# Where the loops' semaphores are raised and cleared in a fused scan and expert kernel

**Profiler page.** How to read it: one execution, slowest core, us unless ns; L and a number is a source line. 1 busy time by engine, 2 the same in 40 slices (tenths; PEclk the granted TensorE clock), 3 DMA queues, 4 the chain that set the end, 5 groups by cost and what they waited for, 6 DMA issues and landing times. The chain is left out here.

```text
span 1666.4 us, 43072 instructions
## 1 busy us (share of the span) xinstructions
PE 1398.7 (84%) x11690; PEld 1104.3 (66%) x11691; DVE 1089.8 (65%) x4493; ACT 783.3 (47%) x2158; POOL 502.0 (30%) x520
## 2 busy tenths in 40 slices
PE   4748999999999999936867760399999999999797
PEld 3626777777777777634445440388888888888686
DVE  3325888888888888847788882266666666666022
ACT  3535767767767767612422310155554454555011
POOL 6200000000000000013577776444444444444000
PEclk8677999999999999967978885699999999999899
DMA  4213334334334334311232332455565555664685
GB/s 148 87 23 106 108 111 148 109 108 151 110 108 136 125 107 132 129 41 54 86 126 101 109 110 82 149 183 182 178 183 182 181 180 176 186 184 143 222 303 194
DMA packets 126310, 228.33 MB, mean 137 GB/s; under 512 B 38194, under 2 KB 83892, under 8 KB 126132
## 3 DMA queue, kind: packets, MB, share of 16 engines
q1 hardware_dynamic: 69488, 132.92, 25.0%
q0 software_dynamic: 20352, 57.37, 9.4%
q10 hardware_dynamic: 36420, 37.44, 8.0%
HBM read 102.21 MB, written 125.44 MB: 137 GB/s over the span
## 5 line engine op out<-in xcount | busy, mean ns | idle before, releaser
L1547 POOL DMA_INDIRECT y_rows<-p_y,p_to x228 | 218.1, 957 | 260.2 <-ACT p_y L1706 145.5
L1597 PE MATMUL p_y<-p_w,p_hT 88*128 x912 | 234.7, 379 | 0.0
L727 POOL TENSOR_TENSOR small<-small,c_minus_half 128x1 f32<-128x1 f32 x32 | 31.3, 979 | 633.3 <-DVE small L840 633.3
L1341 POOL DMA_INDIRECT x_rows<-row,scatter_to x192 | 188.7, 983 | 99.9 <-issue 56.5
L1680 ACT ACTIVATE p_th<-p_h 128x176 f32<-128x176 f32 x230 | 72.9, 317 | 299.4 <-DVE p_picked L1634 189.6
L1579 PE MATMUL p_h<-p_w,p_xT 128*128 x920 | 190.2, 330 | 10.5 <-issue 4.3
L676 ACT ACTIVATE xbd<-xdt 32x128 f32<-32x128 f32 x512 | 157.1, 307 | 39.5 <-DVE xdt L787 33.9
L741 DVE SCALAR_TENSOR_TENSOR acc<-xw,c_conv_w,acc 128x128 f32<-128x128 f32 x480 | 142.9, 348 | 33.6 <-ACT acc L643 29.1
L1650 DVE SCALAR_TENSOR_TENSOR p_h<-p_th,p_h 128x176 f32<-128x176 f32 x230 | 77.7, 338 | 131.3 <-ACT p_th L1680 130.8
L1597 PEld LDWEIGHTS p_y<-p_w,p_hT 88*128 88x128 f32 x912 | 154.9, 190 | 12.4
L1579 PEld LDWEIGHTS p_h<-p_w,p_xT 128*128 128x128 f32 x920 | 138.2, 190 | 35.9 <-issue 29.5
(11 more groups left out here) (250 smaller groups left out, 2846.5 us busy)
## 6 DMA issues: line engine op xcount, KB each, us to landing
x_rows<-fill SPq DMA_DIRECT2D x128, 479.5 KB, 5.2
p_xe<-x_rows ACTq DMA_DIRECT2D x234, 137.0 KB
p_y<-y_rows SPq DMA_DIRECT2D x32, 768.0 KB, 5.3
p_w<-in_w SPq DMA_DIRECT2D x128, 176.0 KB
p_x<-in_x SPq DMA_DIRECT2D x16, 512.0 KB, 3.7
xin<-in_x SPq DMA_DIRECT2D x32, 128.0 KB, 2.1
out<-p_res ACTq DMA_DIRECT2D x8, 512.0 KB, 3.2
y_rows<-p_y,p_to POOLq DMA_INDIRECT x228
```

The source lines that it names most:

```text
L1341: nc.gpsimd.indirect_dma_start(tok["x_rows"], bass.IndirectOffsetOnAxis(ap=tok["scatter_to"][:, r, t, k:k + 1], axis=0), tok["row"][:, r, ...
L1547: pool.indirect_dma_start(y_rows, bass.IndirectOffsetOnAxis(ap=to[:, q], axis=0), ys[:, q], None)\
L1597: last = nc.tensor.matmul(ps_y[q % 2][:, 0:H], hT[:, q % 2, k * TILE:(k + 1) * TILE], w2[:, bass.ds(buffer, 1), k * H:(k + 1) * H].rearran ...
```

**Timings so far.**

- time, median of 3 runs: 1669.63 us (1669.21 to 1671.28)
- time of the profiled execution: 1668.24 us
- its span: 1666.4 us
- mean granted TensorE clock: 0.909 of full speed
- TensorE matmul busy: 1398.7 us, 84%
- VectorE busy: 1089.8 us, 65%
- ScalarE busy: 783.3 us, 47%
- GpSimd busy: 502.0 us, 30%

**Computes.**

```python
# first layer: projection, causal convolution, chunked scan (chunks of 32, 64 heads of 8, state 64)
x = x * jax.lax.rsqrt(jnp.mean(x * x, -1, keepdims=True) + EPS) * ln_weight
proj = jnp.einsum('bth,ph->btp', x, in_proj_w)
gate, xBC, dt = jnp.split(proj, [I, I + CONV_DIM], axis=-1)
...
Y = (Y_diag + Y_off).reshape(b, t, NH, P) + D[None, None, :, None] * Xh
...
out = jnp.einsum('bti,hi->bth', y, out_proj_w)

# second layer: 6 of 64 experts per token, and a shared one
probs = jax.nn.softmax(x @ gate_w.T, axis=-1)
topk_w, topk_idx = jax.lax.top_k(probs, K)
...
h = jax.nn.silu(jnp.einsum('th,eih->tei', x, experts_w1))
y = jnp.einsum('tei,ehi->teh', h, experts_w2)
routed_out = jnp.einsum('teh,te->th', y, combine)
...
x = x + _layernorm(_L0_attn_ref(_layernorm(x)))
x = x + _layernorm(_L0_ffn_ref(_layernorm(x)))
```

**Modification.**

`loop_semaphores` goes. The semaphores of both loops are now made by `build`. VectorE raises the scan's 71 at the head of its part of `prepare`, and the experts' 22 at the head of its part of `tables`; the two blocks that only did this are gone. The two blocks that clear are kept, but each of the five engines now clears every fifth semaphore.

```diff
-@contextmanager
-def loop_semaphores(nc, names):
-    with ExitStack() as ctx:
-        sems = {name: ctx.enter_context(nc.semaphore(name)) for name in names.split()}
-        with nc.Block() as block:
-            @block.vector
-            def _(dve):
-                for s in sems.values():
-                    dve.sem_inc(s, LEAD)
-        yield sems
-        with nc.Block() as block:
-            @block.vector
-            def _(dve):
-                for s in sems.values():
-                    dve.sem_clear(s)
+def clear(nc, sems):
+    with nc.Block() as block:
+        @block.vector
+        def _(dve):
+            for sem in sems[0::5]:
+                dve.sem_clear(sem)
+        @block.scalar
+        def _(act):
+            for sem in sems[1::5]:
+                act.sem_clear(sem)
+        @block.tensor
+        def _(pe):
+            for sem in sems[2::5]:
+                pe.sem_clear(sem)
+        @block.gpsimd
+        def _(pool):
+            for sem in sems[3::5]:
+                pool.sem_clear(sem)
+        @block.sync
+        def _(sp):
+            for sem in sems[4::5]:
+                sp.sem_clear(sem)
...
 # prepare, VectorE
+            for sem in looped:
+                dve.sem_inc(sem, LEAD)
             for g in range(NG + 5):
                 if g < NG:
                     moments(g)
...
 # tables, VectorE
         def _(dve):
+            for sem in looped:
+                dve.sem_inc(sem, LEAD)
             steps = [0]
...
 # build
-            prepare(nc, once, c, src, res, kept, dram["x"], cum_rows)
-            scan(nc, c, res, kept, dram["x"], x_rows, cum_rows)
+            prepare(nc, once, scan_signals.values(), c, src, res, kept, dram["x"], cum_rows)
+            scan(nc, scan_signals, c, res, kept, dram["x"], x_rows, cum_rows)
+            clear(nc, list(scan_signals.values()))
...
-        with ExitStack() as inner:
-            tok["row"] = inner.enter_context(nc.sbuf_tensor("row", [128, 4, GT, ROW], F32))
-            route(nc, once, c, tok, dram["x"], x_rows)
-            tables(nc, once, c, tok, tab_ints, tab_floats)
-        experts(nc, once, c, tok, dram, x_rows, y_rows)
+        with ExitStack() as looped:
+            expert_signals = {name: looped.enter_context(nc.semaphore("loop_" + name)) for name in EXPERT_SIGNALS.split()}
+            with ExitStack() as inner:
+                tok["row"] = inner.enter_context(nc.sbuf_tensor("row", [128, 4, GT, ROW], F32))
+                route(nc, once, c, tok, dram["x"], x_rows)
+                tables(nc, once, expert_signals.values(), c, tok, tab_ints, tab_floats)
+            experts(nc, once, expert_signals, c, tok, dram, x_rows, y_rows)
+            clear(nc, list(expert_signals.values()))
```

More of the change, by code:

```diff
@@ L3 @@
 from concourse import mybir
-from contextlib import ExitStack, contextmanager
+from contextlib import ExitStack
 F32 = mybir.dt.float32
@@ L57, in wait_alone, with prepare @@
     eng.sem_inc(passed, 1)
-@contextmanager
-def loop_semaphores(nc, names):
-    with ExitStack() as ctx:
-        sems = {name: ctx.enter_context(nc.semaphore(name)) for name in names.split()}
-        with nc.Block() as block:
-            @block.vector
-            def _(dve):
-                for s in sems.values():
-                    dve.sem_inc(s, LEAD)
-        yield sems
-        with nc.Block() as block:
-            @block.vector
-            def _(dve):
-                for s in sems.values():
-                    dve.sem_clear(s)
-def prepare(nc, once, c, src, res, kept, x_tiles, cum_rows):
+def clear(nc, sems):
[20 more added lines that the diff above has]
+                sp.sem_clear(sem)
+SCAN_SIGNALS = ("proj_x0 proj_xbc proj_gate tap0 tap0_older0 tap0_older1 conv0 tap1 tap1_older0 tap1_older1 conv taps_halo conv_tanh xbc gate_tanh gate turned_x turned_bc moved_bc b_kept "
+                "cb_done cb_masked cum_loaded0 cum_loaded1 "
+                "d0 d1 d2 d3 e0 e1 e2 e3 m0 m1 m2 m3 x_dt x_dec spread y_diag e_sum e_exp y_off0 y_off1 "
+                "s0 s1 decayed0 state0 decayed1 state1 "
+                "y_scaled y_both y_gated y_sq out_done ms_eps rms xl attn x_loaded0 x_loaded1 filled pool_passed")
+EXPERT_SIGNALS = ("w_loaded x_loaded0 x_loaded1 x_loaded2 x_loaded3 turned xT h tanh silu h_turned hT y y_kept "
+                  "target weight target_kept targets pool_passed act_passed")
+def prepare(nc, once, looped, c, src, res, kept, x_tiles, cum_rows):
     early = ("ident", "minus_half", "ln_w", "w_dt", "dt_bias", "a_log", "later", "whole0", "whole1")
@@ L377, in _, with scan @@
                     decay_sums(3)
[L380 to L390, removed]
+def scan(nc, s, c, res, kept, x_tiles, x_rows, cum_rows):
     cum_t = cum_rows.rearrange("h (n t) -> n h t", t=TILE)
@@ L394, in scan @@
     blank_rows = x_rows.rearrange("(a p b) r -> a p (b r)", p=112, b=FILL // 112)
-    with loop_semaphores(nc, names) as s, ExitStack() as ctx:
+    with ExitStack() as ctx:
         def sb(name, shape):
@@ L1342, in scatter_rows, with tables @@
                                          tok["row"][:, r, t, :], None).then_inc(tok["scattered"][n], 16)
-def tables(nc, once, c, tok, tab_ints, tab_floats):
+def tables(nc, once, looped, c, tok, tab_ints, tab_floats):
     I32 = mybir.dt.int32
@@ L1474, in _, with experts @@
             act.wait_ge(s["ints_loaded"], 32)
-def experts(nc, once, c, tok, dram, x_rows, y_rows):
+def experts(nc, once, s, c, tok, dram, x_rows, y_rows):
     WIDE = 4
@@ L1489, in experts @@
     blank_targets = once("expert_blank_targets")
-    names = ("w_loaded x_loaded0 x_loaded1 x_loaded2 x_loaded3 turned xT h tanh silu h_turned hT y y_kept "
-             "target weight target_kept targets pool_passed act_passed")
-    with loop_semaphores(nc, names) as s, ExitStack() as ctx:
+    with ExitStack() as ctx:
         def sb(name, shape, dt=F32):
@@ L1834, in build @@
         with ExitStack() as inner:
+            scan_signals = {name: inner.enter_context(nc.semaphore("scan_" + name)) for name in SCAN_SIGNALS.split()}
             for name in scan_only:
```

**After the run.** Change in run time: -0.66%.

The median fell from 1669.89 to 1658.38 us (six runs each; 1669.18 to 1672.26 before, 1656.99 to 1663.68 after), a ratio of 0.9934 with a 95% interval of 0.9918 to 0.9949: 11.5 us, or 0.7%, faster.

The account below looks back on a forecast made before the run. No engine's work was taken as the bound, but signal-only blocks on VectorE at four seams while all engines stand still. Savings of 11.9 us, less about 1 us, gave 1658.7 us, range 1655.5 to 1663.5.

Parts of the forecast that it names:

- 11.9 us at the four places: Seams between stages: 5.3 us ahead of the scan, 2.3 ahead of the experts, the rest from spreading clears over five engines.
- about 1 for what might not fit: About 1 us taken off the gain for a slower clear on another engine and increments that do not all fit.
- The number of semaphores: 71 signals for the scan and 22 for the experts, used to price and sum the increments and clears.
- The price of one operation: 0.06 us per signal operation on VectorE, from a 3.0 us difference between two seams over 49 clears.
- an estimated landing of 2 us: After the expert loop, the last scatter's landing was put at 2 us of the 5.3 us seam.
- The price of a block change: At the seams, about 2 us for two block changes; 1.0 us for the one removed ahead of the scan.
- the forecast of 2.3 us: Ahead of the experts, removing one block and 22 increments was to save 2.3 us.
- The clears on five engines: After the scan 71 clears become 15 in a row, saving 3.3 us; behind the experts 22 become 5, saving 1.0.
- The moved increments cost nothing: Increments fit VectorE's waits: 5.2 us for a constant in the first stage, 25 us idle in tables before the experts.
- the strongest counter-case of the forecast: Vanished blocks hid instruction fetch and a loop runs 0.5 us worse per tile over 32 tiles: about 1675 us; slower 0.02.

Follow-up runs that it names:

- the repeat: The changed kernel run once more with no edit, timed against the kernel before: 1661.02 us, ratio 0.9933.

**Why the prediction was right, and where its terms were not.**

**The main cause.** The kernel became 11.5 us faster (0.7%) because instructions that only set or clear semaphores stood one behind the other on VectorE at four places where every other engine waited. The change took 83 increments off these places, and 50 + 16 clears off VectorE's rows, and they became 13.8 us shorter together (27.2 to 13.3 us, mean of three traces before and two after). With the increments alone put back in blocks of their own, the two places ahead of the loops took 9.34 and 6.38 us again instead of 2.84 and 4.12; with the clears alone put back on VectorE, the place after the scan took 6.29 us again instead of 2.20. For these four places the cause is shown. For the whole time it is only in part: with the increments put back the median rose by 3.7 us where the places grew by 8.7, and with the clears put back by 7.9 where they grew by 4.8.

**The time.** 1658.7 us was forecast, 1658.4 measured, inside the range of 1655.5 to 1663.5. The way was right for the reason given, but that the two numbers meet is luck. The forecast took 11.9 us at the four places less about 1 for what might not fit. Measured were 13.8 us there and 4.1 given back elsewhere, which is 9.8 us by the traces; the medians say 11.5, and what the other executions did differently no trace shows.

**The number of semaphores.** The forecast counted 71 and 22, and there are 63 and 20. It divided a difference of 3.0 us by 49 clears and got 0.06 us; with 43 it would have got 0.07. As it then multiplied by 71 and not by 63, the wrong count hardly moved the sum.

**The price of one operation.** It was taken as 0.06 us for increments and clears alike, from two seams that differ in their clears and in an estimated landing of 2 us. Measured on VectorE, an increment is 0.093 us and a clear 0.083 us, each from start to start. This is the term that was mis-sized most: the increments ahead of the scan were worth 6.2 us and not 4.3. It came out low because the place behind the experts holds more than a landing. From the end of the last scatter to the first clear it took 3.35 us in the trace of before, of which the landing was 1.6, the instruction with which GpSimd ends its part of the block 1.03, and the exchange by which all engines leave the block most of the rest. The forecast had about 3 for all this, 2 for the landing and 1 for the block change.

**The price of a block change.** It was taken as 1 us each. After the scan about 0.3 us pass from VectorE's last work to the first clear, and as much from the last clear to its next work. With the two blocks kept and one increment in each of them the seams grew by only 0.4 us, 0.3 without the increment. So 63 increments and one block change are 6.2 + 0.3 = 6.5 us ahead of the scan, and 6.50 was measured; 20 and one are 1.9 + 0.3 = 2.2 us ahead of the experts, and 2.15 was measured. There the forecast of 2.3 us was met because increments taken too cheap and a block taken too dear cancelled.

**The clears on five engines.** 63 in a row became 13, and the place after the scan fell by 4.09 us, where 3.3 was forecast. The clears of the five run side by side, but not at one price: a clear took 0.117 us on TensorE, 0.083 on VectorE and 0.056 to 0.066 on the other three, and TensorE's row ended last. In the trace with the increments doubled VectorE came through its clears without a pause and 0.5 us ahead of TensorE, and the place was 2.19 us long all the same. The forecast had named a slower clear on another engine and set something aside for it, rightly. The place behind the experts fell by 1.09 us, about as forecast (1.0). It varies more than the others, 3.8 to 4.3 us in the five traces with the clears dealt out, as the last scatter landed 1.6 to 2.1 us after its end.

**The moved increments cost nothing,** as forecast, because VectorE waited for a constant early in the first stage (5.2 us before, 4.1 us after) and for a scatter before the experts. The reserve of 1 us for those that might not fit wasn't needed for them. Doubling them used the first wait up, and the last copy of that stage ended 2.2 us later; doubling the 20 in the tables moved nothing.

**What was given back.** The forecast had no term for TensorE's clock. In all three traces of the kernel before, the scan's loop took 610.8 us, and in two of the changed kernel 612.6 and 613.5. The steps from tile to tile in the middle are alike (17.96 to 18.05 us), so the strongest counter-case of the forecast, a worse rhythm in every tile, did not come. The two ends differ. From the first matmul to the end of the first tile it took 54.4 us before and 52.0 and 52.1 after: the clock was up sooner. That the shorter idle time ahead of it is the reason fits, but it isn't shown alone: with the place ahead of the scan at 3.2 us the first tile took 53.4 us, and with it at 9.3 us and the clears dealt out 55.0. The tables by stretch, of the kernel before and then of the changed one, show it over the first 60 us of the scan (third column from the right):

```profile
117.50:147.50 30.00, 19.37 (x75) 14.79 (x77) 8.53 (x25) 12.36 (x38) 0.00 (x0) 0.56 0.25 77
147.50:177.50 30.00, 28.75 (x422) 21.79 (x418) 25.77 (x66) 19.00 (x53) 0.57 (x1) 0.94 0.27 80
```

```profile
111.50:141.50 30.00, 18.96 (x85) 14.42 (x85) 9.13 (x27) 13.14 (x41) 0.00 (x0) 0.66 0.25 77
141.50:171.50 30.00, 28.10 (x428) 21.71 (x427) 27.20 (x67) 20.54 (x58) 1.01 (x1) 1.00 0.34 104
```

At the other end the last two steps went from 33.2 us to 37.3 and 38.4, because the clock stood at 0.50 when the last tile's matmuls began instead of at 1.00. In the first trace, -2.3 and +4.1 make the +1.8 us by which its scan was longer. The Trainium skill, in "TensorE: Matmul & The Clock Gate", section "Part 1: The HAM clock gate (the "warmup" mystery)", says that the slow clock is the default and that activity releases it. The granted clock in these traces agrees: in the changed kernel it fell in a stretch in which TensorE was busy for 3.61 of 6 us, and it came back after a busy one, though not at once, since it was still at 0.50 from 700 to 706 us with TensorE busy throughout.

**What stays open.** Why the clock falls earlier in the last tile in all six traces of kernels with any part of the change, the increments put back included, and in none of the three of the kernel before, was not found: with the increments put back the seam ahead of the scan was as long as before, so the seam's length is not it. Up to the end of the scan that kernel issues what the kernel before does. What it shares with the other five is that the scan's semaphores are made ahead of the first stage, which gives them other numbers (99 to 161 instead of 141 to 203), and that the code behind the scan is another; no run tested either. The effect also differs between two traces of the changed kernel, whose last step but one took 17.6 and 18.7 us. Nor is it shown that the experts' +1.8 us is the change's: the two traces of it differ by 2.2 us themselves, and the three of before by 2.0. With the clears back on VectorE the experts took 491.8 us, 6.2 more than in the repeat, and that too has no known cause. And the increments put back cost only 3.7 us in the median, where the two seams ahead of the loops grew by 8.7 us.

**What to carry to other kernels.**

Look for seams where the idle time of all engines ends at a block's own queue, count what one engine issues there, and move it to an engine's known wait or deal it out over all five, with the fewest for the engine that takes longest for one; keep what you move shorter than the wait. Take their number from the code: here 71 instead of 63 went into every term of the forecast. Then cut the trace at the seams and compare the stretches between them too, since part of the gain can come back as a slower clock elsewhere.

**What the runs showed of the hardware that was not expected.**

- On VectorE an increment of a semaphore by a plain instruction took 0.093 us and a clear 0.083 us from start to start, and the rows of 63 have one pause of 0.45 to 0.52 us. A clear took 0.117 us on TensorE, 0.066 on ScalarE, 0.064 on GpSimd and 0.056 on SyncE. One more block of all five engines cost about 0.3 us.
- Behind a scatter the end of a block holds more than the landing: GpSimd's own last instruction of the block (a `DRAIN`) took 2.01 us ahead of the experts and 1.03 us behind them, after the last scatter had landed, and the other engines left only after it. At the end of `route`, a place that the change doesn't touch, it ended 7.9 us after the last scatter did, with all other engines waiting (1015.54 to 1023.45 us in the first trace of before).
- In three traces of the kernel before, the step times at the end of the scan were the same to 0.02 us (17.11 to 17.12 and 16.05 to 16.06 us), while the granted clock falls and rises in them. In kernels whose scan has the same order of work the last step was another, 19.69 to 19.80 us in six traces, and the one before it varied, from 17.6 to 18.9.
- At 0.50 the 8 matmuls of 128 columns that spread the sums over the heads took 2.07 us, at 1.00 they took 1.16.
